# Scaling fp16 weights by sums of squares, and blending the first kernel from undivided exponentials

**Trace summary.** The page is one execution under the profiler, slowest core; times in us unless marked ns, Lnnn a source line. Parts: engine busy times, 40 slices in busy tenths (PEclk is TensorE's granted clock), DMA queues, the critical chain, the costliest instruction groups (busy, mean ns, idle before and its releaser), DMA issues.

```text
span 117.5 us, 4953 instructions; the slowest of 8 cores (115.5 to 117.8 us)
## 1 busy us (share of the span) xinstructions
PE 92.3 (79%) x2140; PEld 72.0 (61%) x2140; DVE 83.1 (71%) x226; ACT 68.4 (58%) x125; POOL 49.4 (42%) x70
## 2 busy tenths in 40 slices
PE   0001299999699999999999999999989799998400
PEld 0001114688488887878566579999869676777400
DVE  1346998958975888784364899977797695996540
ACT  5000497247599883596878878999931452445400
POOL 3001051998658979768243362560022131004530
PEclk9999999999999999999999999999999999999975
DMA  2999985877787786968993899279000000016956
GB/s 48 263 242 327 278 339 144 280 207 218 202 321 176 232 322 114 383 155 272 314 189 75 178 288 242 43 162 214 31 6 6 0 6 6 0 43 180 258 162 172
DMA packets 14436, 20.84 MB, mean 177 GB/s; under 512 B 7248, under 2 KB 11216, under 8 KB 14416
## 3 DMA queue, kind: packets, MB, share of 16 engines
q1 hardware_dynamic: 14416, 20.54, 62.7%
HBM read 15.82 MB, written 4.72 MB: 175 GB/s over the span
## 4 chain that ended last, share of the span: by engine, by line
PE 60%; DVE 17%; DMA 6%; issue 6%; ACT 4%; POOLq 1%; POOL 1%; SPq 1%; DVEq 0%; ACTq 0%
PE bank L1105 13%; PE bank L1262 6%; DMA xin<-in_x 6%; PE bank L1130 6%; PE bank L1313 5%; PE bank L1131 5%; PE bank L1180 4%; PE bank L1058 4%; PE bank L1196 4%; PE bank L1335 3%; DVE bst L823 2%; DVE u L872 2%; DVE xin L814 2%; PE bank L1253 2%; PE bank L1224 1%
## 5 line engine op out<-in xcount | busy, mean ns | idle before, releaser
L1131 PE MATMUL bank<-g,kernel 64*64 64x384 f16 (+2 forms) x108 | 19.5, 325 | 0.0
L1130 PE MATMUL bank<-o,kernel 64*64 64x384 f16 x108 | 19.3, 326 | 0.0
L1106 PE MATMUL bank<-o,kernel 64*64 64x384 f16 x108 | 19.3, 325 | 0.0
L1105 PE MATMUL bank<-o,kernel 64*64 64x384 f16 x108 | 19.2, 325 | 0.0
L1131 PE MATMUL bank<-o,kernel 64*64 64x384 f16 x108 | 19.2, 325 | 0.0
L1130 PE MATMUL bank<-g,kernel 64*64 64x384 f16 x108 | 19.1, 326 | 0.0
L1105 PE MATMUL bank<-g,kernel 64*64 64x384 f16 x108 | 18.8, 325 | 0.1
L1106 PE MATMUL bank<-g,kernel 64*64 64x384 f16 x108 | 18.8, 325 | 0.0
L495 ACT ACTIVATE o<-bank,kb,wsc 128x384 f16<-128x384 f32 (+1 forms) x14 | 8.7, 635 | 9.1 <-PE bank L1131 9.0
L348 POOL TENSOR_TENSOR g<-norm,g 128x576 f16<-128x576 f32 (+1 forms) x7 | 9.6, 1396 | 8.3 <-ACT g L468 5.1
L461 ACT ACTIVATE norm<-xin,nrm 128x576 f32<-128x576 f32 (+1 forms) x7 | 6.5, 924 | 11.0 <-DVE nrm L708 11.0
(11 more groups left out here) (161 smaller groups left out, 279.5 us busy)
## 6 DMA issues: line engine op xcount, KB each, us to landing
corn<-in_corners SPq DMA_DIRECT2D x14, 544.0 KB, 5.0
xin<-in_x SPq DMA_DIRECT2D x6, 384.0 KB, 8.6
results<-x_scratch SPq DMA_DIRECT2D x16, 144.0 KB, 3.7
corn<-in_corners SPq DMA_DIRECT2D x2, 816.0 KB, 6.7
x_scratch<-xin SPq DMA_DIRECT2D x4, 288.0 KB, 8.9
out<-results SPq DMA_DIRECT2D x2, 576.0 KB, 4.6
out<-results SPq DMA_DIRECT2D x4, 288.0 KB, 3.4
wx<-in_weights SPq DMA_DIRECT2D x2, 384.0 KB, 8.2
```

What stands on the lines that cost most here:

```text
L1105: nc.tensor.matmul(ps[0:64, 0:n_cols], left[0][rows], left[1], start=(n == 0), stop=False)
L1106: ins = nc.tensor.matmul(ps[64:128, 0:n_cols], right[0][rows], right[1], start=(n == 0), stop=False)
L1130: nc.tensor.matmul(ps[64:128, 0:CG * W], right[0][rows], right[1], start=False, stop=last)
L1131: ins = nc.tensor.matmul(ps[0:64, c0:c1], left[0][rows], left[1], start=False, stop=last)
```

**Old kernel.**

| what | value |
|---|---|
| time, median of 3 | 121.22 us |
| profiled execution | 120.28 us, span 117.5 us on the page's core (all cores 115.5 to 117.8 us) |
| TensorE, VectorE, ScalarE, GpSimd busy | 79%, 71%, 58%, 42% |
| mean of a convolution product (64 x 64 x 384), over the page's groups | 325 ns |
| share of the chain that ended last | PE 60%, DVE 17%, DMA 6%, issue 6%, ACT 4% |

**Task.**

```python
x = x + conv(gn(x))       # conv: gates, blended kernels, two 3x3 convolutions
x = x + fourier(gn(x))    # 17 x 17 corners of modes

# inside conv, for x of (16, 32, 96, 96):
gate = softmax(x.mean((-2, -1)) @ gate_w.T + gate_b)              # 7 experts
kw1 = einsum('be,eoihw->boihw', gate, experts_w1) + conv1_w       # one kernel per image
kb1 = gate @ experts_b1 + conv1_b                                 # kw2, kb2 alike
out1 = relu(conv2d(x, kw1, kb1))
out  = x + conv2d(out1, kw2, kb2)
```

**Modification.** The scale of each convolution's weights comes from the sum of their squares: ScalarE squares them with an accumulated sum per partition, a product with ones adds the partitions, and VectorE takes an approximate inverse root by an integer step. The second convolution's squares and scale come later than the first's, in places of their own in the orders of ScalarE, TensorE and VectorE. The first kernel is blended by one product of all eight weight slices with the undivided exponentials (the sum of which is the eighth factor) and one sum over the slices; the division goes into the scale. Warm-up products on TensorE are placed anew.

```diff
-WS = 2.0 ** 8
+WS = 2.0 ** 14
+OS = 2.0 ** -5
+SLACK = 1.04
...
+            def weight_squares(v):
+                act.wait_ge(weights_ld[v], 16)
+                nc.scalar.activation(squared_weights, wx[:, v].rearrange("p e n -> p (e n)"), ACT.Square, accum_out=wsq[:, 2 * v:2 * v + 1]).then_inc(wsq_rows, 1)
+
+            def bias_squares():
+                act.wait_ge(small_ld, 16)
+                nc.scalar.activation(unread_squares[:], eb[:, 0], ACT.Square, accum_out=wsq[:, 1:2]).then_inc(wsq_rows, 1)
+
             def gate_exps(s):
                 act.wait_ge(gate_max, s + 1)
-                nc.scalar.activation(ge[:], lg[:], ACT.Exp, bias=nmx[:], scale=1.0, accum_out=gden[:, 0:1]).then_inc(gate_exp, 1)
+                nc.scalar.activation(ge[:, 0:E], lg[:], ACT.Exp, bias=nmx[:], scale=1.0, accum_out=ge[:, E:EB]).then_inc(gate_exp, 1)
...
             act.wait_ge(zeroed, CLEARED)
             nc.scalar.activation(unread[:], stat[:, 0:1], ACT.Exp)
+            bias_squares()
+            weight_squares(0)
             normalise(0, 0)
             g_high(0, 0)
             normalise(0, 1)
             gate_exps(0)
             g_high(0, 1)
             normalise(0, 2)
+            kernel_high(0, 0)
+            kernel_low()
             g_high(0, 2)
+            act.wait_ge(wsq_rows, 2)
+            weight_squares(1)
             normalise(0, 3)
             g_high(0, 3)
-            kernel_high(0, 0)
-            kernel_low()
             for k in range(4):
                 relu(k, 0)
...
-                step(nc.vector.reciprocal(gden[:, 1:2], gden[:, 0:1]))
-                nc.vector.tensor_scalar(gate[:, s, 0:E], ge[:], gden[:, 1:2], None, ALU.mult).then_inc(gate_done, 1)
+                step(nc.vector.reciprocal(gden[:], ge[:, E:EB]))
+                nc.vector.tensor_scalar(gate[:, s, 0:E], ge[:, 0:E], gden[:], None, ALU.mult).then_inc(gate_done, 1)
                 dve.wait_ge(gate_done, s + 1)
...
-            def largest_weights(v):
-
-                dve.wait_ge(weights_ld[v], 16)
-                nc.vector.tensor_reduce(wabs[:, v:v + 1], wx[:, v], AX_XY, ALU.max, apply_absolute_value=True)
...
-            def blend_first(e):
-
-                if e > 0:
-                    dve.wait_ge(blend_step, e)
-                nc.vector.scalar_tensor_tensor(out=kwacc[:, 0], in0=wx[:, 0, e], scalar=gate[:, 0, e:e + 1],
-                                               in1=wx[:, 0, E] if e == 0 else kwacc[:, 0], op0=ALU.mult, op1=ALU.add).then_inc(blend_step, 1)
+            def roots(v):
+
+                ps = weight_sums_ps[v // 2]
+                value, root, back = (wrt[:, n, v:v + 2 - v // 2] for n in range(3))
+                dve.wait_ge(wsq_all, v // 2 + 1)
+                step(nc.vector.tensor_scalar(value, ps, 1e-30, None, ALU.add))
+                step(nc.vector.tensor_scalar(root.bitcast(I32), value.bitcast(I32), -0.5, float(0x5F3759DF), ALU.mult, ALU.add))
+                step(nc.vector.reciprocal(back, root))
+
+            def scales():
+
+                first, bias = wrt[:, 2, 0:1], wrt[:, 2, 1:2]
+                nc.vector.tensor_scalar(w_sc[:, 0:1], wrt[:, 1, 0:1], WS / SLACK, None, ALU.mult)
+                nc.vector.tensor_scalar(wsc[:, 0:1], first, SLACK / WS, None, ALU.mult)
+                step(nc.vector.tensor_scalar(wsc[:, 6:7], bias, SLACK / BS, None, ALU.mult))
+                step(nc.vector.tensor_scalar(wsc[:, 4:5], first, SLACK * OS, wsc[:, 6:7], ALU.mult, ALU.add))
+                step(nc.vector.reciprocal(o_sc, wsc[:, 4:5]))
+                nc.vector.tensor_scalar(ps_sc[:, 0:1], wsc[:, 0:1], o_sc, 1 / GS, ALU.mult, ALU.mult).then_inc(first_scales, 1)
+
+            def second_scale():
+
+                roots(2)
+                nc.vector.tensor_scalar(w_sc[:, 1:2], wrt[:, 1, 2:3], WS / SLACK, None, ALU.mult).then_inc(second_scales, 1)
+                nc.vector.tensor_scalar(ps_sc[:, 1:2], wrt[:, 2, 2:3], SLACK / WS, wsc[:, 4:5], ALU.mult, ALU.mult).then_inc(second_scales, 1)
+
+            def weigh_first():
+
+                dve.wait_ge(gate_exp, 1)
+                dve.wait_ge(weights_ld[0], 16)
+                nc.vector.tensor_tensor(gated_first, wx[:, 0], ge[:].unsqueeze(2).to_broadcast([P, EB, DX * C]), ALU.mult).then_inc(blend_first_done, 1)
+
+            def blend_first():
+
+                dve.wait_ge(blend_first_done, 1)
+                nc.vector.tensor_scalar(gate_sc, w_sc[:, 0:1], gden[:], None, ALU.mult).then_inc(blend_first_done, 1)
+                nc.vector.tensor_reduce(kwacc[:, 0], gated_first.rearrange("p e n -> p n e"), AX_X, ALU.add).then_inc(blend_first_done, 1)
 
             def halve_first():
 
-                dve.wait_ge(scale_step, 3)
-                dve.wait_ge(blend_step, E)
-                nc.vector.tensor_scalar(halved[:, 0, 0], kwacc[:, 0], w_sc[:, 0:1], None, ALU.mult).then_inc(halved_first, 1)
+                dve.wait_ge(blend_first_done, 3)
+                nc.vector.tensor_scalar(halved[:, 0, 0], kwacc[:, 0], gate_sc, None, ALU.mult).then_inc(halved_first, 1)
                 dve.wait_ge(halved_first, 1)
-                nc.vector.scalar_tensor_tensor(out=halved[:, 0, 1], in0=kwacc[:, 0], scalar=w_sc[:, 0:1], in1=halved[:, 0, 0],
+                nc.vector.scalar_tensor_tensor(out=halved[:, 0, 1], in0=kwacc[:, 0], scalar=gate_sc, in1=halved[:, 0, 0],
                                                op0=ALU.mult, op1=ALU.subtract).then_inc(halved_first, 1)
...
             prep_norm(0)
-            largest_weights(0)
+            roots(0)
             gate_logits(0)
-            largest_weights(1)
-            largest_bias()
+            scales()
+            weigh_first()
             gates(0)
-            blend_first(0)
-            blend_first(1)
-            scales(0)
-            blend_first(2)
-            scales(1)
-            for e in range(3, 6):
-                blend_first(e)
-            scales(2)
-            scales(3)
-            blend_first(6)
+            blend_first()
             halve_first()
-            for n in range(4, 7):
-                scales(n)
             biases(0)
+            second_scale()
             part_stats(1, 0, 6)
...
+            def weight_sums(a, b):
+                pe.wait_ge(wsq_rows, b)
+                nc.tensor.matmul(weight_sums_ps[a // 2], const("ones"), wsq[:, a:b], start=True, stop=True).then_inc(wsq_all, 1)
...
             stats(0)
+            warm(3, fw[0])
+            weight_sums(0, 2)
             logits(0)
-            warm(3, fw[0])
-            pe.wait_ge(wabs_rows, 1)
-            nc.tensor.matmul(small_ps[0:3, P:2 * P], wabs[:], const("ident"), start=True, stop=True).then_inc(wabs_row, 1)
-            warm(2, fw[0])
-            pe.wait_ge(wabs_one, 1)
-            nc.tensor.matmul(small_ps[:, 2 * P:2 * P + 3], const("ones", 3), wone[:, 1:4], start=True, stop=True).then_inc(wabs_all, 1)
-            warm(5, fw[1])
+            warm(10, fw[1])
             kernel_strips(0, 0)
             warm(1, fw[1])
-            convs(0, 28)
+            convs(0, 14)
+            weight_sums(2, 3)
+            convs(14, 28)
             stats(1)
             convs(28, 50)
```

More of the change, by code:

```diff
@@ L99, in conv_fourier_kernel @@
         kernels = [[sb(f"kernel{v}{s}", [P, 2, DX, R * C], F16) for v in range(2)] for s in range(S)]
-        wabs = sb("wabs", [P, 3])
-        wone = sb("wone", [3, 4])
+        wsq = sb("wsq", [P, 3])
+        wrt = sb("wrt", [P, 3, 3])
         wsc = sb("wsc", [P, 10])
+        gate_sc = wsc[:, 7:8]
         w_sc, o_sc, ps_sc = wsc[:, 2:4], wsc[:, 5:6], wsc[:, 8:10]
@@ L119, in conv_fourier_kernel @@
         nmx = sb("nmx", [P, 1])
-        ge = sb("ge", [P, E])
-        gden = sb("gden", [P, 2])
+        ge = sb("ge", [P, EB])
+        gden = sb("gden", [P, 1])
         gate = sb("gate", [P, S, EB])
@@ L127, in conv_fourier_kernel @@
         unread = sb("unread", [P, 1])
+        unread_squares = sb("unread_squares", [P, EB])
         unread_gram = sb("unread_gram", [P, P])
@@ L144, in conv_fourier_kernel @@
         u_room = u[:].rearrange("p v j i q -> p (v j i q)")
-        gated = u_room[:, 0:EB * DX * C].rearrange("p (e n) -> p e n", e=EB)
+        gated, gated_first = (u_room[:, EB * DX * C * n:EB * DX * C * (n + 1)].rearrange("p (e n) -> p e n", e=EB) for n in range(2))
+        squared_weights = u_room[:, 2 * EB * DX * C:3 * EB * DX * C]
         conv_copies = wx[:].rearrange("p v e n -> p (v e n)").rearrange("p (k n) -> p k n", n=CG * W)
@@ L162, in conv_fourier_kernel @@
         lg_ps = small_ps[:, 64:64 + E]
+        weight_sums_ps = [kw_bank[:, 0:2], small_ps[:, 2 * P:2 * P + 1]]
         gram = small_ps[:, 0:P]
@@ L222, in conv_fourier_kernel @@
         out_copy, out_pool = sem("out_copy"), sem("out_pool")
-        dve_step, scale_step, blend_step, pool_step = sem("dve_step"), sem("scale_step"), sem("blend_step"), sem("pool_step")
-        wabs_rows, wabs_row, wabs_one, wabs_all = sem("wabs_rows"), sem("wabs_row"), sem("wabs_one"), sem("wabs_all")
```

(14 more changed lines are left out.)

**Forecast.** It took a serial chain to bound the start, then nearly full TensorE; the convolutions' earlier start is spent in a new wait, leaving +0.3 us (0 to +0.6). Forecast 121.5 us, range 120.0 to 122.8.

**Outcome.** The kernel now needs 1.6% more time.

The changed kernel took 124.11 us (median of 4, 122.04 to 126.40) beside 120.93 us for the kernel before on the same chip; the ratio, formed of undisturbed runs alone (here 122.04 and 122.79 us, without 125.42 and 126.40 us), is 1.0156 with a 95% interval of 1.0083 to 1.0229. That is about 1.9 us slower, where 121.5 us (120.0 to 122.8) had been forecast. The profiled execution took 122.04 us, with spans of 116.8 to 119.4 us (before 115.5 to 117.8 us).

What follows compares the result with a forecast made beforehand.

Steps and rivals of the forecast that it cites:

- faster first products: First convolution products on TensorE: ten unbroken warm products may give back up to 0.7 us more.
- a new wait: TensorE at the second image's statistics and logits: early by 1.4 to 2 us, it waits about that long.
- the early start: Start of the convolutions on TensorE: near 20.2 us, 1.3 to 1.4 us earlier than before.
- the squares' sum: TensorE's sum of the second weights' squares inside the convolutions, awaited by VectorE's second scale: near 23.2 us.
- the second scale: Second weights' scale in VectorE's order before the second image's statistics: done near 23.9 us.
- The halved kernel: Halves of the blended first kernel, before the convolutions: ready near 19.3 instead of 19.89 us.
- The first low half: On VectorE behind the second image's statistics: moves from 26.95 to about 27.6 us.
- 2.7 us of lateness: Second image's statistics on VectorE: begin 2.7 us later than their earlier start at 21.20 us.
- 1.90 us of idle time: VectorE's idle time behind the second image's statistics: the only slack to absorb their 2.7 us delay.
- the term for the wait: TensorE's wait at the second image's statistics and logits, put at about 1.4 to 2 us, spending the early gain.
- VectorE's product for the second image's gate logits: Gate product on VectorE: its end moves from 31.35 to about 31.9 us.
- the strongest other outcome that it named: Second scale comes a microsecond sooner than reckoned and the early start survives: 120.0 us.

**Why the prediction was wrong.**

The forecast was 121.5 us, within 2%, by this sum: convolutions start 1.3 to 1.4 us earlier, faster first products may give back 0.7 us more, a new wait of 1.4 to 2 us on TensorE takes the gain away, and 0 to 0.6 us is left. Measured was a loss of 1.56% (0.83 to 2.29%), about 1.9 us.

**The main cause** is the place of the second convolution's scale in VectorE's order, ahead of the second image's statistics. On the slowest core VectorE idled 3.15 us there for a sum that TensorE makes inside the convolutions; the statistics began at 23.6 to 24.3 us on the eight cores instead of 20.5 to 21.2 us; TensorE, which had started early, stopped 2.0 us for them on every core, and behind the stop its clock fell on some cores. With the scale taken behind the statistics, and its sum in another PSUM bank to allow that, the kernel took 120.30 us (119.03 to 121.50) beside 121.23 us for the kernel before, with all the other work of the change in place. With the statistics alone held back in the old kernel, it became slower by 2.86% (2.04 to 3.68%). So late statistics are enough for a loss, and without them there is none.

**Right: the new wait, and when the early start would come.** On the slowest core of the changed kernel the squares' sum was reckoned near 23.2 us and was read at 22.93; the second scale near 23.9, and was done at 23.79; the wait at 1.4 to 2 us, and was 2.0; the start of the convolutions near 20.2, and was 20.02. The halved kernel, reckoned for 19.3 us and ready at 19.33, was right by luck: VectorE's product and its sum over the slices took 1.06 and 1.44 us instead of 0.94 each, and the product began at 15.67 instead of 16.2 us. The first low half on VectorE was reckoned near 27.6 us, where 2.7 us of lateness less 1.90 us of idle time would make it 27.75; it began at 27.23.

**Failed: the term for the wait was sized without the clock behind it.** The sum took TensorE's rate after the stop as that before it. In the profiled run of the change the granted clock of 28 to 32 us was 0.58 to 0.62 on five of eight cores, and a step took 0.30 us instead of 0.15. The Trainium skill, in "TensorE: Matmul & The Clock Gate", section "What's actually happening", says that a gate between 1.2 and 2.4 GHz is set by how busy TensorE has been of late; the two step times here, 0.30 and 0.15 us, agree. VectorE's product for the second image's gate logits, reckoned to end near 31.9 us, ended at 31.3 to 32.1 us on all eight cores. On the three that kept their clock the logits came at 31.7 to 32.3 us, right behind it; on the five others at 33.1 to 33.6 us, as TensorE itself was late. The time is that of the slowest core, so a fall on any core can count. With the stop filled by products the clock stayed up on all cores, the statistics came as late, and the ratio to the kernel before was 1.0070 instead of 1.0156 and 1.0135: by these ratios the clock cost 0.8 to 1.0 us, and by the mean end of the convolutions 0.6 to 1.1 us, beside about 0.8 us for the late statistics with the clock up (the ratio of 1.0070; the convolutions ended at 68.0 instead of 67.2 us). That the fall delays a core is shown: in the profiled run of the change the five cores that fell had spans of 118.5 to 119.4 us, the three others 116.8 to 118.1 us. Its share of the whole time is not sure, as the work behind the convolutions took 1.1 us longer in the filled kernel for a reason that was not found. So the time rose by an effect that the forecast did not name; the strongest other outcome that it named was a gain.

**Failed: the early start was read from one core.** The timeline read before was that of core 7, where convolutions began at 21.56 us and the first product took 0.53 us. Over the eight cores they began at 20.51 to 21.56 us before (mean 21.1), on five of them with a first product of 0.35 us. After, they began at 19.88 to 20.64 us (mean 20.2). The gain of the start is 0.9 us on the mean, not 1.3 to 1.4, and the further 0.7 us from faster first products was to be had on some cores only (the granted clock reads 1.00 there on all eight, so it does not tell them apart). Likewise the logits before came at 29.8 to 31.6 us, 30.8 on the mean, and core 7, at 31.5, was one of the latest. Against that mean the lateness that remains with the clock up is 1.2 us (32.0 us with the wait filled), not the 0.3 us at which the sum had put the whole loss.

**The sum by measured terms.** Before, the second image's gate logits came at 30.8 us on the mean over the cores. They come 1.1 us earlier with the scale behind the statistics (29.6 us), 2.3 us later than that with the statistics late and the clock up (32.0 us), and 0.3 to 0.9 us later again with the clock fallen on two or five cores (32.2 and 32.8 us; differences of unrounded means). The net of 1.5 to 2.1 us is close to the 1.6 to 1.9 us by which the time rose, and the mean end of the convolutions moved by 1.4 to 1.9 us (from 67.2 to 68.6 and 69.1 us), so from there on little of it is hidden. The means hide the single cores, though: in the old kernel with its statistics held back, the logits were 2.4 us later on the mean and came as late as 34.7 us on a core whose clock fell, and the time rose by 3.5 us. How often a core falls in an unprofiled run stays open.

**What to carry to other kernels.**

When a value that a busy engine makes late is fetched by another engine in order, everything behind the fetch is late too: put the fetch behind the work that the busy engine itself waits for, even if that takes another PSUM bank. Price a new stop of TensorE twice, for its length and for the slower products behind it, and look at all cores: the time is the slowest core's, so one core whose clock falls is enough, and the core whose rows are read may be one whose start was late anyway.

**What the runs showed of the hardware.**

The same stop of 2.0 us was followed by the lower clock level on five of eight cores in one execution, on two in another, and in the old kernel with its statistics held back, where it was 2.0 to 2.2 us, on three; which core it strikes was not the same from run to run, and what tells them apart was not tried. Waits of 0.2 to 1.0 us on six cores of the kernel before were not followed by a fall. The Trainium skill, in "TensorE: Matmul & The Clock Gate", section "HAM oscillation — how this bites in real kernels", tells of a kernel whose clock falls at waits for DMA; here it fell at a wait for VectorE.

VectorE's sum of 768 float32 elements over the outer of two axes, each output reading eight values that lie 96 elements apart, took 1.44 us, where finding the largest absolute value of 768 contiguous elements had taken 0.94 us. That the stride is the reason was not tried; the first kernel was ready in time all the same, as the exponentials came at 15.64 instead of 15.93 us and VectorE's product began at once, at 15.67 us.
